# One semaphore of TensorE per step instead of two, in the expert stage of a gated attention and mixture-of-experts kernel

**Profile.** One profiled execution on the slowest core, in us unless ns is written; L12 is line 12 of the kernel. 1 busy time (PEld: TensorE's weight loads), 2 busy tenths in 40 slices (PEclk: granted clock), 3 DMA queues, 4 the chain that ended last, 5 costly groups with the idle time before them and its releaser, 6 DMA issues.

```text
span 584.3 us, 14401 instructions
## 1 busy us (share of the span) xinstructions
PE 519.1 (89%) x4095; PEld 439.4 (75%) x4095; DVE 470.8 (81%) x1443; ACT 360.4 (62%) x606; POOL 386.5 (66%) x402
## 2 busy tenths in 40 slices
PE   7779898989879899868999999999999999999920
PEld 6457676768667678557888999999999999999810
DVE  6996989898997899893444478988888888888984
ACT  5645757584847575644555676777767676777620
POOL 1047777777777777777400667777777777777773
PEclk9969999898999899997999999999999999999965
DMA  8999999987979363379988899999999999999893
GB/s 301 418 379 352 373 349 374 320 295 279 324 255 304 135 215 138 130 244 236 239 223 246 287 331 330 357 357 344 351 348 357 339 355 357 349 356 347 281 295 98
DMA packets 111288, 174.81 MB, mean 299 GB/s; under 512 B 25072, under 2 KB 68848, under 8 KB 110320
## 3 DMA queue, kind: packets, MB, share of 16 engines
q1 hardware_dynamic: 87280, 108.29, 54.9%
q0 software_dynamic: 18432, 50.36, 26.3%
q10 hardware_dynamic: 5504, 15.24, 7.2%
HBM read 78.41 MB, written 92.27 MB: 292 GB/s over the span
## 4 chain that ended last, share of the span: by engine, by line
PE 52%; POOL 20%; DVE 14%; issue 8%; DMA 3%; SPq 1%; ACT 1%; POOLq 0%; DVEq 0%; ACTq 0%
PE ps L845 25%; POOL slots_d L494 19%; PE ps L867 12%; PE ps L828 8%; PE ps L855 4%; PE ps L719 2%; DVE sw L1156 2%; DVE stats L900 1%; DMA early<-slots_d,slot_at 1%; PE ps L735 1%; PE ps L727 1%; DMA s_all<-in_x 1%; DVE w_all L1073 1%; DVE xnT L952 1%; DMA slots_d<-early,slot_at 1%
## 5 line engine op out<-in xcount | busy, mean ns | idle before, releaser
L517 POOL DMA_INDIRECT early<-slots_d,slot_at x192 | 191.5, 997 | 98.7 <-DMA slots_d<-early 37.1
L494 POOL DMA_INDIRECT slots_d<-early,slot_at x96 | 96.7, 1008 | 61.1 <-issue 27.1
L494 POOL DMA_INDIRECT slots_d<-work,slot_at x96 | 96.1, 1001 | 29.3 <-issue 29.0
L677 ACT ACTIVATE early<-ps 128x512 f32<-128x512 f32 x112 | 66.3, 592 | 63.1 <-PE ps L828 56.3
L845 PE MATMUL ps<-w_all,xnT 128*128 x798 | 99.5, 275 | 0.3 <-issue 0.2
L1156 DVE SCALAR_TENSOR_TENSOR sw<-early,wk,sw 128x256 f32<-128x256 f32 x160 | 78.6, 491 | 7.1 <-DMA early<-slots_d,slot_at 3.8
L845 PEld LDWEIGHTS ps<-w_all,xnT 128*128 128x128 f16 x798 | 75.4, 99 | 9.4 <-issue 0.8
L656 ACT ACTIVATE xnT<-ps 128x1024 f16<-128x1024 f16 x67 | 68.2, 1017 | 5.7 <-PE ps L828 3.2
L828 PE MATMUL ps<-ident,work 128*128 128x128 f16 x796 | 61.2, 220 | 4.4 <-DMA work<-slots_d 4.4
L1180 DVE CAST work<-ps 128x256 f16<-128x256 f32 x75 | 31.6, 422 | 38.2 <-PE ps L828 27.8
L867 PE MATMUL ps<-w_all,work 128*128 x447 | 61.4, 274 | 0.0
(11 more groups left out here) (164 smaller groups left out, 960.3 us busy)
## 6 DMA issues: line engine op xcount, KB each, us to landing
slots_d<-early SPq DMA_DIRECT2D x112, 256.0 KB
work<-slots_d SPq DMA_DIRECT2D x100, 256.0 KB
slots_d<-pad SPq DMA_DIRECT2D x7, 3072.0 KB, 27.6
w_all<-in_wexp ACTq DMA_DIRECT2D x7, 1536.0 KB
slots_d<-work SPq DMA_DIRECT2D x1, 5120.0 KB, 19.8
s_all<-in_x SPq DMA_DIRECT2D x8, 512.0 KB, 10.4
ysh_d<-work ACTq DMA_DIRECT2D x8, 512.0 KB, 8.2
early<-ysh_d SPq DMA_DIRECT2D x32, 128.0 KB
```

The source lines that it names most:

```text
L494: pool.indirect_dma_start(slots_d[:, :], bass.IndirectOffsetOnAxis(ap=slot_at[:, at:at + 1], axis=0), split[b % XN_RING][:, t, :], None).t ...
L517: pool.indirect_dma_start(gath[:, at % GATH_RING, :], None, slots_d[:, :], bass.IndirectOffsetOnAxis(ap=slot_at[:, rank_of(at):rank_of(at) ...
L677: act.activation(y_e[:, p % DEEP, :], ps[:, 2 + p % 2, :], ACT.Copy, scale=1.0 / W_UP).then_inc(s_ey, 1)
```

**Old kernel.**

| | before |
|---|---|
| median of 3 runs | 588.76 us (587.18 to 589.2) |
| profiled execution | 586.09 us, span 584.3 us |
| TensorE busy | 519.1 us, 89% of the span |
| VectorE busy | 470.8 us, 81% |
| ScalarE busy | 360.4 us, 62% |
| GpSimd busy | 386.5 us, 66% |
| TensorE in 340 to 540 us, per 40 us | 40.00 us, granted clock 1.00 |
| VectorE in 340 to 540 us, per 40 us | 34.24 to 35.04 us |

**Task.**

```python
# 32 experts, 6 of them per token, inner size 128
scores = softmax(x @ gate_weight.T)                 # best 3 of 8 groups, then the best 6
for w1, w2, w3, ce in experts:
    h = silu(x @ w1.T) * (x @ w3.T)
    acc = acc + ce[:, None] * (h @ w2.T)
y = acc + silu(x @ sw1.T) * (x @ sw3.T) @ sw2.T     # shared expert
```

**Modification.** The two semaphores become one, `s_step_ps`, which TensorE increments once per step, behind the last of its operations, the up products where the step has any. Every wait on either of the two becomes a wait for the step that held the awaited operation. The odd gathers lose their wait, and follow the even ones, which wait for the end of the step. The table word of the experts' numbers is loaded at the start of a step instead of in front of the up products.

```diff
-FRONTS = [s for s in range(-SOON - 2, PAIRS + LATE)
-          if 0 <= s or s + SOON + 2 in PE_PAIRS]
+STEPS = [s for s in range(-SOON - 2, PAIRS + LATE)
+          if 0 <= s + SOON or s + SOON + 2 in PE_PAIRS]
-def fronts(s):
+def steps_to(s):
-    return sum(q <= s for q in FRONTS)
+    return sum(q <= s for q in STEPS)
...
 # load_slots(p), q = p - DEEP
                 elif by_dma(q):
-                    sp.wait_ge(s_eab_ps, q + 1)
+                    sp.wait_ge(s_step_ps, steps_to(q - SOON))
                 else:
-                    sp.wait_ge(s_front_ps, fronts(q - SOON - 2))
+                    sp.wait_ge(s_step_ps, steps_to(q - SOON - 2))
...
 # gathers
                 elif at % 2 == 0:
-                    pool.wait_ge(s_front_ps, fronts(ahead - 1))
-                else:
-                    pool.wait_ge(s_eab_ps, min(ahead + SOON, PAIRS))
+                    pool.wait_ge(s_step_ps, steps_to(ahead - 1))
...
 # copy_turned(p), silu(p), evict(p) on ScalarE
-                    act.wait_ge(s_front_ps, fronts(p - SOON - 2))
+                    act.wait_ge(s_step_ps, steps_to(p - SOON - 2))
-                act.wait_ge(s_eab_ps, p + 1)
+                act.wait_ge(s_step_ps, steps_to(p - SOON))
-                act.wait_ge(s_front_ps, fronts(p + LATE))
+                act.wait_ge(s_step_ps, steps_to(p + LATE))
...
 # hidden(p) on TensorE
-                mm.then_inc(s_eab_ps, 1)
+                return mm
...
-            def front(n):
+            def step(n):
                 s = n - SOON - 2
-                if s not in FRONTS:
+                load_word(s + SOON + 1)
+                if s not in STEPS:
                     return
                 if 0 <= s < PAIRS:
                     mm = turn_hidden(s)
...
                 if s + SOON + 2 in PE_PAIRS:
                     mm = turn_rows(s + SOON + 2)
-                mm.then_inc(s_front_ps, 1)
-            in_steps((front, SOON + 2, SOON + 2 + PAIRS + LATE), (load_word, SOON + 1, PAIRS),
-                     (hidden, SOON, PAIRS))
+                if 0 <= s + SOON < PAIRS:
+                    mm = hidden(s + SOON)
+                mm.then_inc(s_step_ps, 1)
+            in_steps((step, SOON + 2, SOON + 2 + PAIRS + LATE))
...
 # hidden_rows(p), split_hidden(p) on VectorE
-                    dve.wait_ge(s_front_ps, fronts(p - 2))
+                    dve.wait_ge(s_step_ps, steps_to(p - 2))
-                dve.wait_ge(s_front_ps, fronts(p))
+                dve.wait_ge(s_step_ps, steps_to(p))
```

More of the change, by code:

```diff
@@ L291, in gated_attention_moe @@
         s_slot = sems("s_slot", DEEP)
-        s_front_ps, s_eab_ps = sem("s_front_ps"), sem("s_eab_ps")
+        s_step_ps = sem("s_step_ps")
         s_eT, s_esilu, s_eh = (sem(n) for n in ("s_eT", "s_esilu", "s_eh"))
@@ L511, in _ @@
                 if at >= GATHERS - 2 * TOP_K:
-                    pool.wait_ge(s_front_ps, fronts(at - GATHERS + 2 * TOP_K + PAIRS - 3 + LATE))
+                    pool.wait_ge(s_step_ps, steps_to(at - GATHERS + 2 * TOP_K + PAIRS - 3 + LATE))
                 elif at % 2 == 0:
-                    pool.wait_ge(s_front_ps, fronts(ahead - 1))
-                else:
-                    pool.wait_ge(s_eab_ps, min(ahead + SOON, PAIRS))
+                    pool.wait_ge(s_step_ps, steps_to(ahead - 1))
                 pool.indirect_dma_start(gath[:, at % GATH_RING, :], None, slots_d[:, :],
@@ L653, in copy_turned @@
                     if n >= 3:
-                        act.wait_ge(s_eab_ps, PE_PAIRS[n - 3] + 1)
-                    act.wait_ge(s_front_ps, fronts(p - SOON - 2))
+                        act.wait_ge(s_step_ps, steps_to(PE_PAIRS[n - 3] - SOON))
+                    act.wait_ge(s_step_ps, steps_to(p - SOON - 2))
                     act.activation(x_halves[n % 3], turned_pair(p), ACT.Copy).then_inc(s_eT, 1)
@@ L807, in load_word @@
                     pe.wait_ge(s_tables, 1)
-                if 2 * p % FIELDS == 0:
+                if 0 <= p < PAIRS and 2 * p % FIELDS == 0:
                     packed.extend(registers(nc, ENG.PE, w_packed.bitcast(I32), 2 * p // FIELDS, 1, 0, (1 << 31) - 1))
```

**Outcome.** New time over old: 1.1144, so slower.

The kernel became slower: 657.28 us median (655.05 to 659.18) against 588.64 us, a ratio of 1.1144 with a 95% interval of 1.1112 to 1.1177. That is 68.6 us more, nearly three times the 24 us that were forecast.

A forecast was written before the change was run, and what follows sets the result against it. TensorE was taken to set the expert stage's time until the later signal closes a ring through VectorE, 2.82 us per step against 2.63; 19 us plus up to 8 us, counted as 24 us, gives 613 us, range 600 to 623 us.

The forecast's parts named there:

- a ring through VectorE: Expert stage: end of up products, split, gated rows, next up products; move takes 1.31 us, only 1.16 us spare.
- the other waits have time to spare: Expert stage: split rows used two steps later, slot rows loaded six pairs ahead, gathers asked for six steps ahead.
- the length of the ring: Expert stage, per step: 2.82 us claimed against 2.63 us before, 0.19 us more.
- The terms on VectorE: In the ring: 0.04 us to notice the products' end, then 1.21 us for split and gated rows.
- the way back to TensorE: In the ring, from VectorE's gated rows to TensorE: some 0.04 us.
- gated rows' end to the up products' start: In the ring: some 0.04 us back to TensorE and an estimated 0.06 us of weight load.
- twelve up products: In the ring, on TensorE: about 1.47 us, as they can no longer overlap what went before.
- The sum: Expert stage: 19 us over 100 steps and up to 8 us over 12, counted as 24 us in all.
- the 100 steps whose rows TensorE turns: Expert stage, pair turned on TensorE: 0.19 us lost per step, 19 us over these steps.
- the 12 steps whose pair a DMA turns: Expert stage: lacking 0.45 us of turned rows, they lose 0.64 us each, up to 8 us.
- The rival of no loss: Expert stage: products' end signalled early, VectorE's 1.21 us fits behind 1.33 us; stays 589 us; chance 0.10 within 0.3%.

**Why the prediction was wrong.**

- **The main cause, that the up products end in a ring through VectorE, was right.** Before, VectorE's split of the hidden rows could start while TensorE did the up products; the gated rows, which stand behind the split in VectorE's order and on which the next up products wait, were done 0.95 to 1.16 us before the weights of those products were loaded. The change moved the split's signal 1.31 us back. With that one wait added to the kernel before, and nothing else, it took 662.7 us against 587.26 us; with VectorE alone given back its earlier signal in the changed kernel, 592.05 us. That is the cause of the measured 68.6 us, up to the 5 us that are left in the latter.
- **That the other waits have time to spare was nearly right.** ScalarE's evictions and copies, the loads and both gathers wait for the end of the step in the 592.05 us kernel, which also loads the word with the experts' numbers earlier; all of that together costs 0.8% (0.54% to 1.04%).
- **The step that failed is the length of the ring: 2.82 us per step were forecast, 3.24 us measured, against 2.63 us before.** The terms on VectorE were right (0.02 to 0.04 us to notice and 1.21 us of work). Two terms on TensorE's side were sized too small, and one of them, 0.04 us for the way back to TensorE, had no row behind it:

| term | forecast | measured | without the lookup |
|---|---|---|---|
| gated rows' end to the up products' start | 0.10 us | 0.34 to 0.44 us | 0.15 us |
| twelve up products | 1.47 us | 1.53 to 1.67 us | 1.47 us |
| whole step | 2.82 us | 3.24 us | 2.87 us |

- **What the two terms missed is the work of TensorE's sequencer behind the wait.** The sequencer takes TensorE's waits and register instructions in their order. It works out the address of each weight block in registers: 892 fused operations of 46 ns and 408 of 36 ns over 112 steps, some twelve per step, as many before the change as after. In the traces two of them in a row start 0.10 to 0.12 us apart, though each lasts only 36 or 46 ns, so those of a step take some 1.3 us (an estimate from that spacing). In the changed kernel VectorE finished gated rows at 453.95; the sequencer's wait for them ended at 454.0, and three register operations stood between it and the first weights (columns: line, engine, operation, count, then nanoseconds least/median/most, first and last start):

```profile
L836 PEldq EVENT_SEMAPHORE  x1: 51/51/51, 454.0 to 454.0; - x1
L843 PEldq ALU_OP  x2: 36/36/36, 454.1 to 454.2; - x2
L843 PEldq FUSED_REGOPS  x1: 46/46/46, 454.3 to 454.3; - x1
L843 PEld LDWEIGHTS ps<-w_all,xnT x1: 96/96/96, 454.4 to 454.4; 128*128 128x128 f16 x1
```

  Three more stood between the two pages (454.9 to 455.1), ahead of the second six weights at 455.21. In the kernel before, the same wait ended at 452.7, and nine register operations were started by 453.7, ahead of the first weights at 453.77, so no row of the chain showed them:

```profile
L845 PEldq FUSED_REGOPS  x5: 46/46/46, 452.9 to 453.7; - x5
L845 PEldq ALU_OP  x4: 36/36/36, 452.8 to 453.6; - x4
```

  With the addresses made constants, which also drops the loads of the words, the changed kernel took 618.34 us, and its step of 2.87 us is within 0.05 us of the forecast.
- **The rule behind it.** The Trainium skill, in "Perfetto Trace Analysis", section "Per-engine timelines", has an instruction of the sequencer alone wait in the sequencer, which takes up the next one only when it is done. The trace of the changed kernel agrees: the wait ended at 454.0, and the register operations and the weights followed one after the other at 454.1, 454.2, 454.3 and 454.4.
- **The sum then carries the error.** At 0.61 us more per step (3.24 against 2.63 us), the 100 steps whose rows TensorE turns make 61 us, where 19 us were forecast; the 12 steps whose pair a DMA turns are left with about 9 of the 70.0 us by which the stage grew (an estimate), where up to 8 us were forecast.
- **The rival of no loss was wrong.** It supposed that the end of the products is signalled sooner than the profile's modelled end, so that VectorE's 1.21 us fit behind the 1.33 us of turns and second products. The split started 0.02 to 0.04 us behind that end. The 1.21 us alone would fit, but even without the lookup the way there and back (0.04 and 0.15 us) would not, and twelve products that start after a wait take 1.47 us where they took 1.31 us.

A reading that would have misled: the chain of waits after the change gives ScalarE's copy 20% of the stretch from 440 to 470 us, as the releaser of the up products. That copy writes another tile than the one that the products read. With the gated rows put ahead of the split in VectorE's order, and ScalarE's waits as the change left them, the time fell from 657.28 to 604.3 us.

**What to carry to other kernels.**

Before two signals are merged into the later one, follow for each engine that waits on them what the signalling engine needs back from it, in that engine's own order of work; a spare time of at most 1.16 us against a move of 1.31 us cost 11%. If such a ring closes, price the way back by what stands between the wait and the next product on the waiting engine, register work included, and take that work by the spacing of its starts and not by its durations; the chain of a trace in which the engine never waits hides it. Where the signal must stay late, the operation that the other engine waits for should stand first in the order: here the gated rows ahead of the split took 52 us back.

**What the runs showed of the hardware that was not expected.**

Register work of TensorE that costs nothing while the engine runs without a wait made 0.37 us per step visible once it had one: a step of 3.24 us with the lookup and its loads, 2.87 us with constant addresses. By their records its register operations last 36 and 46 ns, but they start 0.10 to 0.12 us apart. The load of one word into TensorE's registers has a median of 302 ns in the trace of the kernel before, 304 ns in that of the changed kernel, and 560 ns, with 1208 ns the longest, in the kernel that differs from the changed one in VectorE's signal alone; what makes it longer there is not shown (nanoseconds least/median/most):

```profile
L68 PEldq TENSOR_LOAD <-early x38: 296/560/1208, 263.2 to 556.8; - x38
```

Moved alone to the start of the step in the kernel before, the same load changed nothing (588.85 against 589.05 us); with the single count and the gated rows first, moving it back behind the turned rows was worth 7 us (604.3 to 597.61 us).
